# Source features of a graph attention layer brought into three stationary slots by SyncE's transfers instead of ScalarE's copy into two

## The edit

SyncE's loop moves the 128 x 128 tile of features into a slot of `hp` with a transfer from SBUF to SBUF, before its load of the count block; `hp` has three slots, and TensorE waits for the transfer's semaphore. ScalarE's copy in each step goes away. The columns of ones are placed in three slots.

```diff
-        tiles = sb("tiles", [128, 9920])
+        tiles = sb("tiles", [128, 10176])
...
-        hp = [tiles[:, 3 * NP + s * 256:...].rearrange("p (g n) -> p g n", g=2) for s in range(2)]
+        hp = [tiles[:, 3 * NP + s * 256:...].rearrange("p (g n) -> p g n", g=2) for s in range(3)]
...
             def attention(layer):
                 rows_out(layer)
+                sp.wait_ge(S("ones_placed"), layer + 1)
+                sp.wait_ge(S("nm_ready"), NM_ATT[layer])
...
                     def body(t, c, k):
                         n = rows_of(t)
+                        sp.wait_ge(S("hp_free"), t + (base + 1))
+                        features = NM[0:n, t, :] if isinstance(t, int) else NM[:, bass.ds(t, 1), :].rearrange("p o n -> p (o n)")
+                        sp.dma_start(hp[c % 3][0:n, :, :].rearrange("p g (e n) -> p g e n", e=2)[:, :, :, 0:HC],
+                                     features.rearrange("p (g e n) -> p g e n", g=2, e=2)).then_inc(S(f"features_in{c % 3}"), 16)
                         sp.wait_ge(S("w_made"), t * 2 + (2 * base + 2))
                         sp.dma_start(B[c % 2][0:n, :], count_m[cols_of(t), q * AW:(q + 1) * AW]).then_inc(S(f"block_in{c % 2}"), 16)
...
-                def attend(m, t, c, g):
+                def attend(m, t, c, k, g):
                     if g == 0:
-                        pe.wait_ge(S("hp_made"), t + (NT * m + 1))
+                        pe.wait_ge(S(f"features_in{c % 3}"), (k * 2 + c // 3) * 16 + 16)
                     pe.wait_ge(S("w_made"), t * 2 + (2 * NT * m + g + 5))
...
-                            last = mm(acc[g][u][64 * e:64 * e + 64], hp[c % 2][0:n, g, 64 * e:64 * e + 64],
+                            last = mm(acc[g][u][64 * e:64 * e + 64], hp[c % 3][0:n, g, 64 * e:64 * e + 64],
                                       U[c % 3][0:n, 2 * g + e, u * AH:(u + 1) * AH], first, stop)
...
-                for s in range(2):
+                for s in range(3):
                     for g in range(2):
                         for e in range(2):
                             o(A_(hp[s][:, g, 64 * e + HC:64 * e + 2 * HC], ones_m[:, 0:HC], ACT.Copy))
+                act.nop().then_inc(S("ones_placed"), 1)
...
-                def copy_features(m, t, c):
-
-                    act.wait_ge(S("hp_free"), t + (NT * m + 2))
-                    n = rows_of(t)
-                    t_nm = NM[0:n, t, :] if isinstance(t, int) else NM[:, bass.ds(t, 1), :].rearrange("p o n -> p (o n)")
-                    A_(hp[c % 2][0:n, :, :].rearrange("p g (e n) -> p g e n", e=2)[:, :, :, 0:HC],
-                       t_nm.rearrange("p (g e n) -> p g e n", g=2, e=2), ACT.Copy).then_inc(S("hp_made"), 1)
...
                         exp_d(m, t, c, 3)
-                        copy_features(m, t, c)
```

More of the change, by code:

```diff
@@ L242, in graph_layers @@
         U = [tiles[:, s * NP:(s + 1) * NP].rearrange("p (h n) -> p h n", h=HEADS) for s in range(3)]
-        hp = [tiles[:, 3 * NP + s * 256:3 * NP + (s + 1) * 256].rearrange("p (g n) -> p g n", g=2) for s in range(2)]
+        hp = [tiles[:, 3 * NP + s * 256:3 * NP + (s + 1) * 256].rearrange("p (g n) -> p g n", g=2) for s in range(3)]
         smaxD = tiles[0:TP, 0:NT * D]
@@ L811, in body @@
                                 add_row(*to, g)
-                            attend(m, t, c, g)
+                            attend(m, t, c, k, g)
                     sweep6(pe, m, body)
```

## The computation

```python
def gat_layer(x, W, a_s, a_d, b, src, dst):
    h = (x @ W).reshape(-1, H, C)                    # H = 4 heads, C = 32
    al_src = jnp.einsum('nhc,hc->nh', h, a_s)
    al_dst = jnp.einsum('nhc,hc->nh', h, a_d)
    e = jax.nn.leaky_relu(al_src[src] + al_dst[dst], NEG_SLOPE)
    m = jax.ops.segment_max(e, dst, num_segments=N)
    w = jnp.exp(e - m[dst])
    denom = jax.ops.segment_sum(w, dst, num_segments=N)
    alpha = w / jnp.maximum(denom[dst], 1e-16)
    msg = h[src] * alpha[:, :, None]
    out = jax.ops.segment_sum(msg, dst, num_segments=N)
    return out.reshape(-1, H * C) + b
```

## Baseline

| what | before |
|---|---|
| median of 3 runs | 6729.58 us |
| the profiled execution's own time | 6733.23 us |
| its span | 6731.5 us |
| mean granted TensorE clock, share of full speed | 0.652 |
| busy: TensorE, VectorE, ScalarE, GpSimd | 3408.4, 3195.6, 1848.6, 3285.6 us |
| attention sweeps, layer 0 | 2361 to 3153 us of the span |
| attention sweeps, layer 1 | 3625 to 4405 us of the span |
| ScalarE's feature copy (L1036) | 200 times, 296 ns |
| count block to landing (L461) | median 3.2 us in the sweeps of layer 0 |

### One profiled run, no edit

One profiled execution on the slowest core, in us unless ns is written; L12 is line 12 of the kernel. 1 busy time (PEld: TensorE's weight loads), 2 busy tenths in 40 slices (PEclk: granted clock), 3 DMA queues, 4 the chain that ended last, 5 costly groups with the idle time before them and its releaser, 6 DMA issues.

```text
span 6731.5 us, 55841 instructions
## 1 busy us (share of the span) xinstructions
PE 3408.4 (51%) x14965; PEld 1771.1 (26%) x14966; DVE 3195.6 (47%) x4059; ACT 1848.6 (27%) x2842; POOL 3285.6 (49%) x2602
## 2 busy tenths in 40 slices
PE   1311111111126567776334777778889882444444
PEld 0211111111112211112332111134444442333333
DVE  4455555444459967775997777720011114111111
ACT  0100000000024367666443766720011123000001
POOL 0477777777778877787870000000000003777774
PEclk5555555555567777767556767779999995555555
DMA  9312122222259522222993222247645545222222
GB/s 412 87 0 1 0 0 1 1 1 1 1 163 352 188 82 67 71 57 77 311 307 99 66 71 57 57 175 255 247 175 207 202 155 176 52 52 52 52 52 42
DMA packets 341562, 744.37 MB, mean 111 GB/s; under 512 B 170495, under 2 KB 247913, under 8 KB 301925
## 3 DMA queue, kind: packets, MB, share of 16 engines
q1 hardware_dynamic: 171504, 686.10, 29.2%
q0 software_dynamic: 163840, 54.71, 8.8%
q10 hardware_dynamic: 6146, 2.68, 0.2%
HBM read 549.51 MB, written 187.36 MB: 109 GB/s over the span
## 4 chain that ended last, share of the span: by engine, by line
PE 25%; issue 23%; POOL 13%; DMA 13%; ACT 11%; DVE 8%; ACTq 1%; POOLq 1%; SPq 1%; DVEq 0%
PE PS L605 21%; POOL edge_weight_and_count L552 11%; DMA edge_weight_and_count<-weight_and_count,target 4%; DVE feature_major L1316 4%; DMA tiles<-message_table,gather_index 4%; ACT tiles L1029 4%; ACT PS L1016 3%; DMA tiles<-edge_weight_and_count 3%; POOL tiles L583 2%; PE PS L772 2%; PE PS L706 1%; ACT tiles L1023 1%; ACT tiles L1036 1%; PE PS L630 1%; DMA message_table<-tiles 1%
## 5 line engine op out<-in xcount | busy, mean ns | idle before, releaser
L583 POOL DMA_INDIRECT tiles<-message_table,gather_index x808 | 774.9, 959 | 2374.5 <-DMA message_table<-tiles 2128.6
L552 POOL DMA_INDIRECT edge_weight_and_count<-weight_and_count,target x784 | 1240.8, 1583 | 686.6 <-issue 251.0
L572 POOL DMA_INDIRECT sorted_edges<-record_slot,place_slot x784 | 1123.6, 1433 | 299.3 <-issue 217.5
L605 PE MATMUL PS<-tiles 128*64 128x392 f32 (+1 forms) x3200 | 883.5, 689 | 366.6 <-ACT tiles L1036 348.6
L1381 DVE SCALAR_TENSOR_TENSOR tiles<-tiles,copies_then_records 128x1568 f32<-128x1568 f32 (+1 forms) x400 | 715.5, 1789 | 424.9 <-ACT tiles L1023 408.1
L605 PE MATMUL PS<-tiles,stationary_tile 128*128 128x448 f32 (+1 forms) x2100 | 807.2, 548 | 22.3 <-ACT stationary_tile L922 22.2
L867 PE MATMUL PS<-tiles 128*128 128x128 f32 x1616 | 491.7, 460 | 612.7 <-DMA tiles<-message_table,gather_index 612.7
L1316 DVE SCALAR_TENSOR_TENSOR feature_major<-tiles,s,feature_major 128x1600 f32<-128x1600 f32 (+3 forms) x384 | 679.5, 1850 | 42.9 <-ACT tiles L980 42.5
L867 PEld LDWEIGHTS PS<-tiles 128*128 128x128 f32 x1616 | 374.6, 322 | 730.4 <-issue 730.4
L1480 DVE TENSOR_TENSOR tiles<-lane_row,edges 128x1024 f32<-128x1024 f32 x101 | 123.6, 1226 | 880.9 <-PE PS L867 871.3
L605 PEld LDWEIGHTS PS<-tiles,stationary_tile 128*128 128x128 f32 (+1 forms) x2100 | 404.4, 193 | 422.5 <-issue 397.5
(11 more groups left out here) (223 smaller groups left out, 3892.0 us busy)
## 6 DMA issues: line engine op xcount, KB each, us to landing
tiles<-edge_weight_turned SPq DMA_DIRECT2D x72, 1568.0 KB, 7.7
tiles<-edge_count SPq DMA_DIRECT2D x72, 1568.0 KB, 7.4
tiles<-edge_weight_and_count SPq DMA_DIRECT2D x48, 1600.0 KB, 8.8
edge_weight_and_count<-tiles SPq DMA_DIRECT2D x48, 1568.0 KB, 39.3
copies_then_records<-edge_count SPq DMA_DIRECT2D x192, 392.0 KB, 3.2
tiles<-edge_weight_and_count SPq DMA_DIRECT2D x48, 1536.0 KB, 9.1
edge_weight_turned<-copies_then_records SPq DMA_DIRECT2D x48, 768.0 KB, 4.7
edge_count<-copies_then_records SPq DMA_DIRECT2D x24, 800.0 KB, 4.5
```

The costliest lines, as they stand in the source:

```text
L552: nc.gpsimd.indirect_dma_start(out=edge_d, out_offset=bass.IndirectOffsetOnAxis(ap=idx[:, s, a:a + 1], axis=0), in_=pay[:, s, a, :], in_of ...
L572: nc.gpsimd.indirect_dma_start(out=rec_d, out_offset=bass.IndirectOffsetOnAxis(ap=place_slot[:, s, a:a + 1], axis=0), in_=rec_slot[:, s, a ...
L583: nc.gpsimd.indirect_dma_start(out=msg[:, s, a, :], out_offset=None, in_=table_d, in_offset=bass.IndirectOffsetOnAxis(ap=gs[:, s, a:a + 1] ...
L605: return nc.tensor.matmul(out_ap, lhsT, rhs, start=start, stop=stop)
```

## Timing with the edit

The kernel now needs 4.9% less time.

The changed kernel takes 6400.43 us (median of 8 runs, 6370.17 to 6418.25) against 6729.8 us for the kernel before (median of 8 runs in the same comparison). The ratio is 0.9506, with a 95% interval of 0.9485 to 0.9527: 4.9% faster, 329 us.

What follows compares the result with a forecast made beforehand. With group 0 freed from the copy, VectorE was to bound full-clock steps and TensorE half-clock steps. 6730 us less 160 us for 200 steps and 50 us for the clock gave about 6520 us, range 6370 to 6650 us.

Steps and rivals of the forecast that it cites:

- both terms of the saving: In the attention sweeps: 160 us from 200 shorter steps, and a further 50 us or so from more time at full clock.
- The copy releases the first group, and a transfer ahead of time takes that away: Attention sweeps: ScalarE's feature copy releases TensorE's group 0; with features carried three slots ahead, group 0 waits only for VectorE's tile.
- VectorE bounds the full-clock step at about 5.7 us, saving 0.8 us: Full-clock sweep steps: two weighings and two logits, 5.6 us, bound a step at about 5.7 us, against 6.52 us before.
- TensorE bounds the half-clock step at about 7.4 us, saving 0.8 us: Half-clock sweep steps: TensorE, busy 7.3 us of a step, makes it about 7.4 us, against 8.20 us before.
- Two thirds of the time at full clock, worth 50 us: Attention sweeps: if two thirds of the time is at full clock, a further 50 us or so goes.
- the 70 us for all steps at half clock: Attention sweeps: were all steps at half clock, only about 70 us would be saved.
- Fewer gaps bring the clock up: TensorE in the sweeps: idling less at either clock level, it was expected to run more steps at the high one.
- The feature transfer in its many small pieces might delay the count blocks (6870 us): SyncE's queue: 512 pieces of 128 bytes make VectorE wait 1.5 us per step, near 6870 us; little weight, slower 0.04.

## Looking back

### Why the prediction was right in direction and kind, and short in size

The main cause of the measured outcome is the place of ScalarE's copy. Before the change the copy was the last of ScalarE's seven operations in a step, TensorE's first group of multiplies waited for it (0.98 us idle at half clock, 2.24 us at full clock), and ScalarE's next step waited for the row that TensorE adds behind that group. With the copy moved to the front of ScalarE's step in the kernel before, two slots and no transfer, the kernel took 6366.94 us, ratio 0.9488 (0.9449 to 0.9527); the change itself has 0.9506 (0.9485 to 0.9527). The forecast was 6520 us with a range of 6370 to 6650; the measured 6400.43 us lies near the low end, because both terms of the saving were too small.

- **The copy releases the first group, and a transfer ahead of time takes that away.** Right. With the copy left last and a third slot added there was no gain (0.9995, 0.9985 to 1.0005). With the transfers kept but the group made to wait for ScalarE's last exponential, the kernel took 6692.27 us. ScalarE's 0.3 us of work was not the point, since the two kernels that still do all 200 copies, only first in the step, have the whole gain (6359.17 us with three slots, 6366.94 us with two).
- **VectorE bounds the full-clock step at about 5.7 us, saving 0.8 us.** The mechanism was right and the size was off; this is the term that was mis-sized most. VectorE does go without a gap, but a step takes 5.30 us. The forecast added the mean durations of four instructions, 5.6 us, and some room on top. In the trace two weighings in a row show 3.49 us and two logits 1.98 us, 5.47 us together, and they start again after 5.30 us, because neighbouring records overlap. The trace of the kernel before already had this: from start to start a weighing took 1.71 us there and two logits 1.89 us, which gives an estimate of 2 x 1.71 + 1.89 = 5.31 us for a step. Against a median of 6.59 us before, a full-clock step saves 1.29 us.
- **TensorE bounds the half-clock step at about 7.4 us, saving 0.8 us.** Nearly right: 8.34 us became 7.26 us, 1.08 us saved. The step before was read from one pair of rows at 8.20 us, and the median was longer. In a half-clock stretch of the changed kernel TensorE had no gap, and its two groups with their two rows took 7.15 us.
- **Two thirds of the time at full clock, worth 50 us.** The share was right and its price short. By the granted clock of 0.85, TensorE had the full clock in 70% of the time of these steps; before, by 0.72, in 44%. With the forecast's own steps of 5.7 and 7.4 us, going from 44% to two thirds of the time is worth 74 us and not 50, so this term was too small by its own numbers. Nor does the 70 us for all steps at half clock come out: 198 steps of 7.4 us are 1465 us, 37 less than the 1502 before. Full-clock steps went from 84 to 142 of 198. The means of the three kinds of step (full clock, half clock, changed within) were 6.72, 8.40 and 8.03 us before and are 5.45, 7.25 and 6.83 us after. With the new lengths and the old shares the 198 steps would take 1262 us where they took 1502 before, a saving of 240 us where 160 were forecast. With the shares as they became they take 1170 us, another 92 us where 50 were forecast. So 210 us were forecast and 329 measured.
- **Fewer gaps bring the clock up.** Shown for the old loop: with useless matmuls put into TensorE's gap in the kernel before, the granted clock in layer 0 went from 0.73 to 0.94 and the kernel took 6585.52 us, with full-clock steps of the old length. The clock records of all these traces have two levels, 0.5 and 1.0 of 2.4 GHz. The Trainium skill, page "TensorE: Matmul & The Clock Gate", section "What's actually happening", describes the same two levels and says that recent activity releases the higher one; the traces agree, with the two levels and with the filler's 0.94.
- **The feature transfer in its many small pieces might delay the count blocks (6870 us).** It did not. VectorE waited once for a block in layer 0, 5.5 us against 5.1 us before. By the packet records of the sweeps of layer 0, a piece of 128 bytes took 13 ns of a DMA engine and a row of a count block (3136 bytes) 176 ns in the mean, so 512 pieces cost 6.7 us spread over 16 engines. The Trainium skill, page "DMA: Bandwidth & Descriptors", section "Why small descriptors are slow (HBM only)", says that transfers between places in SBUF are spared the penalty of small pieces; here the DMA share rose from 0.23 to 0.35, and full-clock steps took 5.30 us with the transfer as with the early copy.

What stays open: whether the transfer is any better or worse than the early copy (the intervals overlap), and why the transfer with only two slots is granted the full clock so much more rarely (44 of 198 steps, 6560.78 us).

### What to carry to other kernels

When another engine waits for the last of several operations, look whether that operation needs to be last. A copy that reads nothing made in its step can be issued first, before one thinks of another engine or another buffer for it; here that alone gave the whole gain. To size a gain of this kind, take the start-to-start time of a run of the next bounding engine's instructions and not the sum of their durations, and count the steps at each TensorE clock: by that count 92 of the 332 us came through the clock. And don't take a waited-for operation's duration for what its removal gives: here a record of 0.30 us was worth 0.09 us of the loop.

### What the runs showed of the hardware that was not expected

GpSimd writes sorted edges with indirect DMAs beside the sweeps. This group on the page of the kernel with the copy first and two slots, and then on that of the changed kernel (count, busy us and mean ns of one, idle before):

```profile
L572 POOL DMA_INDIRECT sorted_edges<-record_slot,place_slot x784 | 1595.9, 2036 | 300.7 <-issue 218.5
```

```profile
L578 POOL DMA_INDIRECT sorted_edges<-record_slot,place_slot x784 | 1377.6, 1757 | 297.6 <-issue 216.1
```

One instruction took 2036 ns in the mean with the copy first in two slots and 1757 ns in the changed kernel; before the change it was 1433 ns. In the changed kernel the last of them started at 3826.1 us of the span, before at 3515.0 us. The whole difference lies in the sweeps: within the steps of layer 0 the mean was 1445 ns with VectorE busy 72% of the time (before), 2256 ns with 92% (changed) and 2992 ns with 94% (copy first, two slots). Where VectorE has no gap, one takes 4.99 us and the next starts 5.3 us later, one in a step; this is the kernel with the copy first and three slots:

```profile
2699.38 4.99 POOL L572 DMA_INDIRECT sorted_edges<-record_slot,place_slot  x1 [0.30 <-issue]
...
2704.67 4.99 POOL L572 DMA_INDIRECT sorted_edges<-record_slot,place_slot  x1 [0.30 <-issue]
```

VectorE's busy share alone does not explain it: ahead of the sweeps (1941 to 2361 us, kernel before) VectorE was 94% busy with other instructions, and one took 1460 ns. ScalarE is busier in the same steps too, and that VectorE's weighings and logits are the cause was not tested. It cost nothing here, since the changed kernel reads the sorted edges at 5132.8 us, more than 1000 us later.
